# A graph network in four layers on one core: degrees counted in the sort, table biases written into PSUM, second banks for layer 2

### Which function is being tuned?

```python
edge_index = jnp.stack([src, dst])
x = _layernorm(x + L0(x, src, dst))
x = _layernorm(x + L1(x, edge_index))
x = _layernorm(x + L2(x, edge_index))
x = _layernorm(x + L3(x, edge_index))

def L0(h, src, dst):
    agg = segment_sum(h[src], dst, n)
    deg = segment_sum(ones, src, n)
    return relu(agg @ kernel * (deg ** -0.5)[:, None] + bias)

def L1(x, edge_index):                      # begins with four products of x, here called tables
    # x @ w_s2d + b_s2d, x @ w_d2s + b_d2s and the two halves of x @ w_e1 (+ b_e1),
    # gathered by edge, weighted by a score, summed by node and divided by in_deg and out_deg
    in_deg = maximum(segment_sum(ones, dst, n), 1.0)
    out_deg = maximum(segment_sum(ones, src, n), 1.0)

def L2(x, edge_index):
    inp = x @ fc_w.T + fc_b
    h = relu(sage(x, f_lw, f_lb, f_rw))     # mean over incoming edges @ lw.T + lb + x @ rw.T
    return relu(sage(h, n_lw, n_lb, n_rw) + inp)
```

### Which lines change?

- In the sort, the rank counts of an order keep one PSUM bank instead of two that took turns: `after` of the last tile and `before` of this one are added, instead of three products. In the banks that come free the degrees are counted: ScalarE makes past = Sign(iota_w + past_place), TensorE adds past x one-hot of every tile, and at the end a product with step_down takes neighbouring differences.
- `load_tables` loses its degree loop; late edges are counted only if some exist; deg ** -0.5 is computed on VectorE (`inverse_root`) rather than by a power on GpSimd.
- In `layer0` ScalarE, after copying a table out of a bank, writes the biases into that bank, and the product adds onto them; the two bias products go.
- In layer 2 ps_y and ps_inp have two banks each in place of one, the second pass has two for ps_sum, and the waits are loosened to match.

```diff
+def inverse_root(ch, dve, out, of, half, tmp):
+
+    ch(dve.tensor_scalar(tmp.bitcast(I32), of.bitcast(I32), 1, None, ALU.logical_shift_right))
+    ch(dve.tensor_scalar(out.bitcast(I32), tmp.bitcast(I32), -1.0, float(0x5F3759DF), ALU.mult, ALU.add))
+    ch(dve.tensor_scalar(half, of, -0.5, None, ALU.mult))
+    for _ in range(4):
+        ch(dve.tensor_tensor(tmp, out, out, ALU.mult))
+        ch(dve.tensor_tensor(tmp, tmp, half, ALU.mult))
+        ch(dve.scalar_tensor_tensor(out, tmp, 1.5, out, ALU.add, ALU.mult))
+    ch(dve.tensor_scalar(tmp, of, 0.0, BIG, ALU.is_equal, ALU.mult))
+    ch(dve.tensor_scalar(tmp, tmp, BIG, None, ALU.mult))
+    ch(dve.tensor_tensor(out, out, tmp, ALU.add))
 
...
                                pattern=[[1, P]], channel_multiplier=-1).then_inc(consts, 1)
+            pool.affine_select(out=t["step_down"][:, :], in_=t["step_down"][:, :], compare_op=ALU.not_equal, fill=1.0, base=1,
+                               pattern=[[-1, W]], channel_multiplier=1).then_inc(consts, 1)
...
+            dve.wait_ge(consts, 8)
+            ch(dve.tensor_tensor(t["step_down"][:, :], t["ident"][0:W, 0:W], t["step_down"][:, :], ALU.subtract))
+            ch(dve.tensor_tensor(t["step_down"][:, 0:1], t["step_down"][:, 0:1], t["ident"][0:W, W - 1:W], ALU.add))
...
+            ch(dve.tensor_scalar(t["past_place"][:, :, :], t["win"][:, :, :], -1.0, 0.5, ALU.mult, ALU.add))
...
+            ch(dve.memset(wts["table_bias"][:, 3 * D:4 * D], 0.0))
+            ch(dve.tensor_copy(wts["table_bias"][:, 0:3 * D], b[0:W, 0:3 * D]))
...
+            def places(i, c):
+                tile = i.count(c, 1)
+                wait(act, used, tile - M + 1)
+                for k in range(2):
+                    act.activation(past[:, c % M, k, :], t["iota_w"][:, :], ACT.Sign, bias=t["past_place"][:, k, bass.ds(tile, 1)]).then_inc(to_place, 1)
...
                 r, tile = c % M, i.count(c, 1)
-                wait(dve, rank, (tile - M + 3) * 2)
+                wait(dve, used, tile - M + 2)
...
                     wait(dve, taken, tile * 2 + k - 1)
-                    dve.tensor_tensor_reduce(junk[:, k, :], hotw[:, c % M, k, :], ps_rank[k][c % 2][:, 0:NW], 1.0, 0.0, ALU.mult,
+                    dve.tensor_tensor_reduce(junk[:, k, :], hotw[:, c % M, k, :], ps_rank[k][:, 0:NW], 1.0, 0.0, ALU.mult,
                                              ALU.add, pos[:, c % RING, k:k + 1]).then_inc(taken, 1)
...
-            dve.tensor_scalar(differ[:, :], ps_node[:, 0:NW], 0.5, None, ALU.mult).then_inc(node_sb, 1)
-            dve.tensor_scalar(late_f[:, :], ps_late[0][0:1, 16:18], float(P * z.nt), None, ALU.min).then_inc(node_sb, 1)
-            dve.wait_ge(node_sb, 2)
-            dve.tensor_tensor(t["n_self"][:, 1:NW], differ[:, 1:NW], differ[:, 0:NW - 1], ALU.subtract)
-            dve.tensor_tensor(t["n_self"][:, 0:1], differ[:, 0:1], differ[:, NW - 1:NW], ALU.add)
-            dve.tensor_copy(t["n_late"][:, 0:2], late_f[:, :])
-            dve.tensor_tensor(t["n_late"][:, 2:3], late_f[:, 0:1], late_f[:, 1:2], ALU.max).then_inc(node_sb, 1)
+            dve.tensor_scalar(differ[:, 2, :], ps_node[:, 0:NW], 0.5, None, ALU.mult).then_inc(node_sb, 1)
+            dve.tensor_scalar(late_f[:, :], ps_late[0][0:1, 16:19], float(P * z.nt), None, ALU.min).then_inc(node_sb, 1)
+            for k in range(2):
+                dve.tensor_copy(differ[:, k, :], ps_deg[k][:, 0:NW]).then_inc(node_sb, 1)
+            dve.wait_ge(node_sb, 4)
+            dve.tensor_tensor(t["n_self"][:, 1:NW], differ[:, 2, 1:NW], differ[:, 2, 0:NW - 1], ALU.subtract).then_inc(node_sb, 1)
+            dve.tensor_tensor(t["n_self"][:, 0:1], differ[:, 2, 0:1], differ[:, 2, NW - 1:NW], ALU.add).then_inc(node_sb, 1)
+            dve.tensor_copy(t["n_late"][:, :], late_f[:, :])
+            dve.wait_ge(differed, 1)
+            dve.wait_ge(node_sb, 6)
+            for k in range(2):
+                dve.tensor_tensor(t["degree"][:, k, :], t["n_self"][:, :], ps_rank[k][0:W, 0:NW], ALU.add)
 
...
                 for k in range(2):
-                    add = lambda part, at: pe.matmul(ps_rank[k][c % 2][:, 0:NW], part[:, :], hotw[:, at % M, k, :], start=False, stop=True,
+                    add = lambda part, at: pe.matmul(ps_rank[k][:, 0:NW], part[:, :], hotw[:, at % M, k, :], start=False, stop=True,
                                                      skip_group_check=True)
-                    wait(pe, taken, (tile - 2) * 2 + k + 1)
-                    if not isinstance(tile, int) or tile >= 2:
-                        add(t["after"], c - 2)
+                    wait(pe, taken, (tile - 1) * 2 + k + 1)
                     if not isinstance(tile, int) or tile >= 1:
-                        add(t["ones"], c - 1)
+                        add(t["after"], c - 1)
                     pe.wait_ge(hot, tile * 2 + k + 1)
                     add(t["before"], c).then_inc(rank, 1)
+                pe.wait_ge(to_place, tile * 2 + 2)
+                for k in range(2):
+                    ins = pe.matmul(ps_deg[k][:, 0:NW], past[:, c % M, k, :], hotw[:, c % M, k, :], start=False, stop=False)
+                ins.then_inc(used, 1)
 
             def count_late(i, c):
...
-            pe.matmul(ps_late[0][:, 16:18], t["ones32"][:, :], t["many"][:, :], start=False, stop=True).then_inc(counted, 1)
+            pe.matmul(ps_late[0][:, 16:18], t["ones32"][:, :], t["many"][:, :], start=False, stop=True)
+            for k in range(2):
+                pe.matmul(ps_deg[k][:, 0:NW], zeros[:, 0:W], zeros[:, 0:NW], start=False, stop=True)
+            pe.matmul(ps_late[0][:, 18:19], t["ones32"][:, :], t["many"][:, 0:1], start=True, stop=True).then_inc(counted, 1)
+            pe.wait_ge(node_sb, 4)
+            for k in range(2):
+                ins = pe.matmul(ps_rank[k][0:W, 0:NW], t["step_down"][:, :], differ[:, k, :], start=True, stop=True)
+            ins.then_inc(differed, 1)
 
         @block.gpsimd
...
+        def behind(eng, tile):
+
             total = eng.value_load(t["n_late"][0:1, 2:3], min_val=0, max_val=P * z.nt)
-            with eng.If(total > P * LATE):
-                with eng.Fori(1, z.batches) as i:
-                    tile(i)
+            with eng.If(total > 0):
+                tile(FIRST, 0)
+                with eng.Fori(FIRST + 1, z.batches) as i:
+                    tile(i, i - FIRST)
...
         @block.gpsimd
         def _(pool):
-            pool.iota(t["rs_out"][:, :].rearrange("p (g w) -> p g w", w=G), [[GN, z.ng], [1, G]], base=0, channel_multiplier=G,
+            pool.iota(beyond[:, :].rearrange("p (g w) -> p g w", w=G), [[GN, z.ng], [1, G]], base=0, channel_multiplier=G,
                       allow_small_or_imprecise_dtypes=True).then_inc(ids, 1)
-            wait_then_step(pool, based, 1, step)
-            pool.tensor_tensor(t["rs_out"][:, :], t["rs_out"][:, :], t["pow"][0:W, 0:1].to_broadcast([W, NW]), ALU.pow).then_inc(ids, 1)
 
         @block.vector
         def _(dve):
...
+            def add_late(i, n):
...
+            behind(dve, add_late)
+            last = Chain(dve, fin)
+            for k in range(2):
+                last(dve.tensor_scalar(inv[k][:, :], n_dir[k], 1.0, None, ALU.max))
+                last(dve.reciprocal(inv[k][:, :], inv[k][:, :]))
+            last(dve.tensor_scalar(t["n_self1"][:, :], t["n_self"][:, :], 1.0, None, ALU.add))
+            dve.wait_ge(ids, 1)
+            last(dve.tensor_scalar(beyond[:, :], beyond[:, :], float(z.n), None, ALU.is_ge))
+            last(dve.tensor_tensor(beyond[:, :], beyond[:, :], n_dir[1], ALU.add))
+            inverse_root(last, dve, t["rs_out"][:, :], beyond[:, :], root[:, :], part[:, :])
+
...
-            def one_hot(i, c):
-                g = fix(i, c, LONG)
-                wait(dve, counted, g - 4 + 1)
...
-                    ins = dve.tensor_tensor(hot_d[:, c % 4, k, :, :], t["slot_place"][:, k, bass.ds(g * G, G)].unsqueeze(2).to_broadcast(shape),
-                                            t["iota_w"][:, :].unsqueeze(1).to_broadcast(shape), ALU.is_equal)
-                ins.then_inc(hot, 1)
-
-            def degrees(i, c):
...
-                dve.wait_ge(counted, g + 1)
-                part = bass.ds(g * G - 12, 16)
-                for k in range(2):
-                    ins = dve.tensor_tensor(n_dir[k][:, part], t["n_self"][:, part], ps_deg[k][half][0:W, 0:16], ALU.add)
-                ins.then_inc(degree, 1)
-            steps(dve, [(2, degrees), (0, one_hot)], 0, z.ng, LONG)
-            dve.wait_ge(degree, z.ng // 4)
-
-            def add_late(i):
...
-            listed(dve, add_late)
-            last = Chain(dve, fin)
-            for k in range(2):
-                last(dve.tensor_scalar(inv[k][:, :], n_dir[k][:, :], 1.0, None, ALU.max))
-                last(dve.reciprocal(inv[k][:, :], inv[k][:, :]))
-            last(dve.tensor_scalar(t["n_self1"][:, :], t["n_self"][:, :], 1.0, None, ALU.add))
-            dve.wait_ge(ids, 1)
```

(121 more changed lines are left out.)

30 lines of the change are left out of this document (13 added, 17 removed).

### What does the profiler show before the change?

The page is one execution under the profiler, slowest core; times in us unless marked ns, Lnnn a source line. Parts: engine busy times, 40 slices in busy tenths (PEclk is TensorE's granted clock), DMA queues, the critical chain, the costliest instruction groups (busy, mean ns, idle before and its releaser), DMA issues. The chain is left out here.

```text
span 6612.5 us, 143427 instructions
## 1 busy us (share of the span) xinstructions
PE 5394.7 (82%) x34299; PEld 4027.0 (61%) x34299; DVE 5116.6 (77%) x19011; ACT 3409.7 (52%) x9480; POOL 4411.1 (67%) x4091
## 2 busy tenths in 40 slices
PE   3777777246999958888888688868999899999996
PEld 1333333244666636666666488867888677777774
DVE  9988888366999948888888634437888698888995
ACT  2444333004666637777777523325666455555553
POOL 2777777537888758888888477757777555555552
PEclk9999999557999979999999899989999899999997
DMA  5400000005998869999999589979999666555662
GB/s 203 143 2 2 2 2 2 6 1 166 273 271 272 260 179 241 240 239 240 240 242 239 144 252 260 260 206 299 326 323 324 187 177 168 159 164 162 167 174 85
DMA packets 701909, 1207.06 MB, mean 183 GB/s; under 512 B 126358, under 2 KB 359158, under 8 KB 701584
## 3 DMA queue, kind: packets, MB, share of 16 engines
q1 hardware_dynamic: 564080, 934.51, 48.2%
q0 software_dynamic: 137504, 269.36, 16.3%
HBM read 784.62 MB, written 418.94 MB: 182 GB/s over the span
## 5 line engine op out<-in xcount | busy, mean ns | idle before, releaser
L972 POOL TENSOR_TENSOR l_rstd<-l_rstd,pow 112x4 f32<-112x4 f32 x336 | 413.5, 1231 | 552.6 <-DVE l_rstd L967 547.8
L983 ACT ACTIVATE l_new<-l_res,l_shift,l_rstd 112x128 f32<-112x128 f32 x1344 | 552.9, 487 | 257.4 <-DVE l_shift L977 254.3
L1006 POOL DMA_INDIRECT l_rows_in<-heads_rows,l_idx_in x448 | 554.6, 1238 | 132.1 <-issue 125.5
L571 POOL DMA_INDIRECT edges_dst<-carry_r,idx x448 | 441.9, 986 | 245.2 <-issue 243.7
L432 ACT ACTIVATE to_win<-iota_win,past_win 128x448 bf16<-128x448 f16 x784 | 460.9, 656 | 267.4 <-PE ps_node L533 204.4
L472 DVE CUSTOM_DVE_ANT_0 junk<-hotw,ps_rank 128x448 f32<-128x448 bf16 x896 | 520.2, 612 | 101.1 <-PE ps_rank L535 70.0
L1006 POOL DMA_INDIRECT l_rows_in<-in_x,l_idx_in x448 | 495.5, 1106 | 130.2 <-issue 124.1
L1006 POOL DMA_INDIRECT l_rows_out<-other_rows,l_idx_out x448 | 489.1, 1092 | 136.5 <-issue 124.7
L1006 POOL DMA_INDIRECT l2a_rows_in<-x_rows,l2a_idx_in x448 | 429.9, 960 | 180.5 <-issue 161.6
L1006 POOL DMA_INDIRECT l_rows_in<-own_rows,l_idx_in x448 | 458.2, 1023 | 129.4 <-issue 116.3
L1006 POOL DMA_INDIRECT l2b_rows_in<-h_rows,l2b_idx_in x448 | 451.2, 1007 | 132.9 <-issue 127.5
(11 more groups left out here) (453 smaller groups left out, 17225.6 us busy)
## 6 DMA issues: line engine op xcount, KB each, us to landing
state_rows<-l_state SPq DMA_DIRECT2D x112, 469.0 KB, 4.5
heads_rows<-l2b_heads SPq DMA_DIRECT2D x112, 455.0 KB
l_late<-late_dst SPq DMA_DIRECT2D x224, 224.0 KB
x_rows<-l_new SPq DMA_DIRECT2D x224, 224.0 KB
own_rows<-l_tab SPq DMA_DIRECT2D x112, 448.0 KB
other_rows<-l_tab SPq DMA_DIRECT2D x112, 448.0 KB
l_other<-other_rows SPq DMA_DIRECT2D x112, 448.0 KB
l_own<-own_rows SPq DMA_DIRECT2D x112, 448.0 KB
```

The lines of the kernel that those rows point to most:

```text
L571: pool.indirect_dma_start(dram["edges"][k], bass.IndirectOffsetOnAxis(ap=idx[:, r, k:k + 1], axis=0), carry[:, r, k, :], None, bounds_chec ...
L972: pool.tensor_tensor(self.rstd[:, b, :], self.rstd[:, b, :], self.t["pow"][0:W, 0:G], ALU.pow).then_inc(self.rstd_ready, 1)
L983: ins = act.activation(out[:, w, :], r[:, w, :], ACT.Identity, scale=self.rstd[:, b, w:w + 1], bias=self.shift[:, b, w:w + 1])
L1006: pool.indirect_dma_start(self.rows[:, r, w, :], None, self.table, bass.IndirectOffsetOnAxis(ap=self.idx[:, r, w:w + 1], axis=0)).then_inc ...
```

### How long did it take before?

| what | us |
|---|---|
| time, median of 3 runs | 6621.22 (6616.40 to 6621.51) |
| the profiled execution | 6614.46, its span 6612.5 |
| busy over the span | PE 5394.7, DVE 5116.6, POOL 4411.1, ACT 3409.7 |

### Faster or slower?

Change in run time: -2.5%.

The changed kernel takes 6452.67 us, median of 4 runs (6441.78 to 6454.65), against 6618.81 us of the kernel before beside it: the ratio is 0.9749, with a 95% interval of 0.9732 to 0.9766. The profiled execution took 6454.65 us; its span is 6452.9 us, 159.6 us less than the span before; the medians differ by 166.1 us.

What follows compares the result with a forecast made beforehand. The prediction took GpSimd's indirect DMAs to mostly set the pace where the change acts, with ScalarE becoming layer 0's limit. Sum: 6621 - 200 + 55 - 15 + 5 = 6466 us; predicted 6465 us, range 6415 to 6530.

Steps and rivals of the forecast that it cites:

- the stretch between the sort and layer 0: Behind the sort: the degree loop goes, the power moves to VectorE, the late-edge pass is skipped; net minus 200 us.
- some 130 for the loop, 10 for late edges and 61 for the power: Behind the sort: loop about 130 us and late edges about 10 go; GpSimd's 71.8 us power becomes about 11 on VectorE.
- The sort, forecast unchanged with 5 us of set-up: Sort: GpSimd's indirect DMAs mostly set the pace, so one bank per order changes nothing beyond about 5 us of set-up.
- The strongest way to a slower kernel that I gave: Sort: single rank bank puts TensorE into VectorE's loop, 3.0 us per tile; 220 us lost, 6690 us; chance of slower 0.04.
- 2.51 us per tile: Sort: 203 tiles pass in 510 us, 2.51 us each, before the change.
- taking bias products off TensorE buys nothing: Layer 0: GpSimd's four DMAs and one power fill each 6.79 us group, so relieving TensorE gains nothing.
- ScalarE's writes into PSUM make ScalarE the limit: Layer 0: ScalarE becomes the limit at 7.1 to 7.4 us per group, plus 55 us over 112 groups.
- 6.79: Layer 0: time per group before the change, 450/66.25 = 6.79 us, filled by GpSimd.
- 4.03 + 3.1: Layer 0, ScalarE per group: 4.03 us busy before, plus about 3.1 us for four PSUM writes, each waiting for its copy.
- Layer 2, forecast at minus 15 us: Layer 2: paced by GpSimd; second banks take away some waits of 12 and 24 us, minus 15 us.

### Why was the prediction right, and the steps that missed?

I forecast 6465 us (6415 to 6530) and faster with a chance of 0.93; the kernel took 6452.7 us, against 6618.8 before. One step was wrong, one rested on a reason that is not shown, and the sizes of others missed in both directions; that the sum came within 12 us is in part luck.

- **The main cause of the gain: the loop that counted degrees and GpSimd's one large power are gone from the stretch between the sort and layer 0. It was forecast to shrink by 200 us and shrank by 194.4.** Before, the degree loop held VectorE and TensorE for 132.3 us with nothing beside it, and GpSimd then took one power over 112x448 numbers: GpSimd's timeline has a wait of 156.49 us and a power of 71.77 us in a row. After, the sorted lists are read and the gathers of layer 0 begin 65.7 us after the sort instead of 260.1. Putting only the power back on GpSimd made this stretch 53.8 us longer (the whole kernel took 6526.1 us). The stretch after the change also holds 6.8 us in which layer 0's banks are cleared and filled with the biases: with the bias products put back it lasted 58.9 us. Without them the gain is 201.2 us, and 147.4 of it fall to the loop and the skipped pass over late edges (edges that found no slot left in their window). That is a difference, since neither was put back; in the trace before, the loop took 132.3 us and the pass 7.2, and 8 us are not placed. I had split the 200 us into some 130 for the loop, 10 for late edges and 61 for the power; the last is 7 too much and the first two together 7 too little. The power gave less in part because, where it was put back, 4.7 us of VectorE's copies ran beside it. The root on VectorE took 10.7 us (18 operations from 1292.47 to 1303.15 us in the trace), forecast 11.

- **The sort, forecast unchanged with 5 us of set-up, measured +2.0 us.** Of these, 1.7 us lie ahead of the sort's first DMA, as set-up. With one bank per order TensorE must wait for VectorE's read of a bank before it adds to it again. But GpSimd's indirect DMAs went on at 0.98 us each with 0.30 us between, 198 of each order in 510 us in both traces. VectorE's reads waited 47.0 us for TensorE in that stretch, against 38.2 us with two banks: 9 us more in 510, which the stage did not feel: from its first to its last DMA it took 1155.3 us before and 1155.6 after. ScalarE's new writes cost 0.37 us each, two per tile, and found room. The strongest way to a slower kernel that I gave, 3.0 us per tile, did not come. What I called 2.51 us per tile was VectorE's count in that window; GpSimd's pace is 510/198 = 2.58 us.

- **Layer 0: ScalarE became the limit as forecast, but its cost was mis-sized, and one reason is not shown.** I forecast that taking bias products off TensorE buys nothing, because GpSimd sets the pace, and that ScalarE's writes into PSUM make ScalarE the limit, for 55 us. With the biases left out altogether TensorE had 55 us of 550 less to do and the gathers took 759.6 us, as with the products (760.0): less work for TensorE bought nothing. That GpSimd was the reason is not shown: VectorE was busy 524.97 of 550 us and waited for no other engine, and no run took work from either. In the changed kernel ScalarE is busy 589.2 of 600 us, and the profile shows nothing that it waits for. With the products put back the kernel took 6410.5 us, so the writes cost 42.2 us: 17 over the gathers, 13 in the drain to layer 1, 7 ahead of the first gather, and 5 that layer 0 does not hold. Three terms of the forecast were mis-sized. ScalarE's load before was 369.02 / 80 = 4.61 us per group and not 4.03, as the stretch that I took it from (1800 to 2400 us) ran on for 110 us after the last gather of the layer, at 2290.3 us. The four writes added 2.3 us of busy time per group (4.61 to 6.91) and not 3.1; a copy and its write take 1.14 us from one window to the next. And the pace before was 6.88 us per group, not 6.79, as my window held the start of the layer. That 4.03 + 3.1 came near the measured 7.04 us is luck: with the true load my price for the writes would have given 7.7. The rise, 7.04 - 6.88 us over 112 groups, is 18 us. What I left out, the drain and the filling of the banks ahead of the first gather, made up part of the 55.

- **Layer 2, forecast at minus 15 us: this step was wrong.** With the single banks put back the kernel took 6448.4 us against 6452.7, the two within each other's spread, and the passes took 606.6 and 737.2 us against 606.3 and 735.0. I had read the 23 us that GpSimd's power waits for VectorE in the second pass, and VectorE's 77.5 us for TensorE, as a loop through the one bank. The second banks left these waits nearly as they were: 20.9 us for GpSimd's power, 81.4 us for VectorE. What sets the pace there instead, the trace suggests and no run shows: the DMA engines have a share of 1.06 over 500 us at 321 GB/s before the change, and ScalarE waits 145.4 us for the store of the pass's result (heads_rows), 143.7 us after the change. TensorE, busy 461.45 of the 500 us, is the other candidate. A second bank lets one engine run further ahead of the next; here that gave nothing. In the first pass the waits of GpSimd for its index list were 12.1 us before and 13.8 after.

Two errors nearly cancelled: layer 0's cost was put 13 us too high (55 against 42), and layer 2 was given 15 us of gain that did not come. With the measured terms, 6618.8 - 201.2 + 42.2 + 2.0 + 0, the sum is 6462 us; the 9 us left to 6452.7 have no term, and the traces show 4 of them in layer 1, whose own stages the change leaves as they were.

The trick of layer 0 has a condition that the kernel meets. By the Trainium skill, PSUM — Partial Sum Buffer, section "PSUM: the matmul accumulator", writes of ScalarE and VectorE neither set nor clear the bits that make a product add to what lies in PSUM; the product adds where an earlier product has set them. The changed kernel makes sure of that with a product of zeros for each bank ahead of ScalarE's first write: the trace shows ScalarE's first write released by it. No run here left it out, so no run shows the rule. It is part of the 6.8 us by which layer 0 begins later than with the bias products.

### What carries over to other kernels?

Look first for stretches in which most engines stand still: here 228 us of GpSimd's timeline held one wait and one slow instruction, and moving the count into a stage with idle ScalarE time was worth far more than everything done inside the busy layers. Before work moves from one engine to another, ask whether the first is the limit at all: TensorE at 100% busy was not, and the engine that took the work became it; the same change without that part is 42 us faster. A change of several parts should be timed in parts, since this one carries a loss of 42 us and a part worth nothing under a gain of 201 us.

### What did the runs show of the hardware?

- **A fully busy engine that was not the limit.** In layer 0 TensorE was busy 549.7 of 550 us; with 10% of its work removed it was busy 494.9 us and the stage took as long. Matmul ends are modelled, and a busy share of 100% alone did not say what bounds.

- **GpSimd's indirect DMAs are longer beside some operations of VectorE.** At the start of layer 0, with VectorE mostly idle, a gather took 0.95 to 0.97 us. In 550 us of the steady state of the kernel before, the 80 gathers that began during VectorE's read of ps_y (one input from PSUM) took 0.95 us each, the 79 that began during the addition of the residual (two SBUF inputs) 1.18 us, and the 80 that began during the one-hot, just ahead of other operations with two SBUF inputs, 1.38 us. These are the second, third and first gather of each group, but the place in the group alone is not the reason: in the second pass of layer 2 the third gather took 1.17 us in the 37 groups in which it began during the residual's addition, and 0.95 us in the other 40. The Trainium skill, SBUF — State Buffer, section "SBUF: two separate sides", describes one port pair that VectorE and GpSimd share as a lock, taken by VectorE operations with two SBUF inputs, among others, against GpSimd operations that read SBUF. The 0.95, 1.18 and 1.38 us agree with it, as a correlation, if a gather counts as such an operation (it reads its list of indices there); no run here took VectorE's operations away. So part of GpSimd's 6.88 us per group is probably VectorE's doing.

- **An engine that is held back can show no wait.** In the changed kernel ScalarE set layer 0's pace, and GpSimd, at 7.04 us per group, still showed only 4.7 us of idle time before its powers and none for its index lists in 600 us; instead its third gather of each group went from 1.18 to 1.32 us on average. VectorE showed only 4.0 us of waits for another engine there. Rows of GpSimd that leave no gap, which I took as proof of the limit in the sort, layer 0 and layer 2, are weaker evidence than removing work from its rivals. What exactly lengthens that gather stays open.

- **One power over 448 numbers per partition took 71.77 us on GpSimd**, in both kernels that had it, while a power over 4 numbers per partition took 1.06 to 1.30 us on average; the 18 VectorE operations that replace the large one took 10.7 us.
